# One of 34 gather rounds fetched row by row from the sync engine and ScalarE

**Profiler page.** One profiled execution on the slowest core, in us unless ns is written; L12 is line 12 of the kernel. 1 busy time (PEld: TensorE's weight loads), 2 busy tenths in 40 slices (PEclk: granted clock), 3 DMA queues, 4 the chain that ended last, 5 costly groups with the idle time before them and its releaser, 6 DMA issues. The chain is left out here.

```text
span 1312.3 us, 10134 instructions
## 1 busy us (share of the span) xinstructions
PE 345.6 (26%) x1853; PEld 234.7 (18%) x1853; DVE 801.0 (61%) x1640; ACT 153.2 (12%) x450; POOL 811.5 (62%) x851
## 2 busy tenths in 40 slices
PE   4834434312121212121212121212111111112296
PEld 3623322201010101010101010101010110101274
DVE  6999998755454555555555555555555555556375
ACT  2422221000000000000000000000000000000066
POOL 2000000777777777777777777777777777777574
PEclk9967675555555555555555555555555555555599
DMA  4511101566666666666666666665666666666456
GB/s 128 163 40 40 39 20 56 183 213 207 222 202 226 194 228 208 218 201 221 211 211 211 219 203 220 202 223 199 228 200 220 206 218 213 210 216 208 140 173 191
DMA packets 80142, 240.44 MB, mean 183 GB/s; under 512 B 17999, under 2 KB 25534, under 8 KB 80126
## 3 DMA queue, kind: packets, MB, share of 16 engines
q0 software_dynamic: 39984, 109.24, 28.9%
q1 hardware_dynamic: 40142, 131.03, 27.4%
HBM read 124.24 MB, written 115.95 MB: 183 GB/s over the span
## 5 line engine op out<-in xcount | busy, mean ns | idle before, releaser
L404 POOL DMA_INDIRECT ring<-h_rows,nbr_now x782 | 755.8, 966 | 447.2 <-issue 237.9
L940 DVE SCALAR_TENSOR_TENSOR runmax<-runmax,same_now,ring 128x256 f32<-128x256 f32 x782 | 381.4, 488 | 441.2 <-DMA ring<-h_rows,nbr_now 419.7
L556 PE MATMUL tp<-hot_i,hot_p 128*128 128x50 bf16 x782 | 40.9, 219 | 721.8 <-DVE hot_i L917 721.8
L556 PEld LDWEIGHTS tp<-hot_i,hot_p 128*128 128x128 bf16 x782 | 34.8, 119 | 754.0 <-DVE hot_i L917 754.0
L915 DVE TENSOR_TENSOR hot_p<-bp,node_p 128x2176 bf16<-128x2176 f32 x46 | 111.4, 2421 | 4.9 <-issue 4.3
L534 PE MATMUL mm_ps<-w_cat,xt 128*125 128x256 f32 x200 | 103.5, 671 | 22.9 <-ACT xt L457 22.9
L741 DVE TENSOR_TENSOR ring<-ring 128x256 f32<-128x256 f32 (+5 forms) x238 | 106.3, 447 | 3.5
L742 DVE TENSOR_TENSOR ring<-ring 128x256 f32<-128x256 f32 (+5 forms) x238 | 105.4, 443 | 0.0
L457 ACT COPY xt<-xt_ps 128x250 f32<-128x250 f32 x150 | 54.5, 368 | 365.9 <-PE xt_ps L428 316.6
L650 ACT COPY nbr_now<-nbr 128x17 int32 (+1 forms) x46 | 9.4, 207 | 545.2 <-DVE runmax L940 545.0
L534 PEld LDWEIGHTS mm_ps<-w_cat,xt 128*125 128x125 f32 x200 | 57.8, 320 | 52.0 <-ACT xt L457 42.5
(11 more groups left out here) (120 smaller groups left out, 338.2 us busy)
## 6 DMA issues: line engine op xcount, KB each, us to landing
running_max<-runmax SPq DMA_DIRECT2D x92, 640.0 KB
running_max<-runmax SPq DMA_DIRECT2D x46, 512.0 KB
running_max<-runmax SPq DMA_DIRECT2D x46, 384.0 KB, 3.1
ring<-h_rows,nbr_now POOLq DMA_INDIRECT x782, 3.0
x_again<-in_x SPq DMA_DIRECT2D x50, 125.0 KB
runmax<-in_x SPq DMA_DIRECT2D x10, 560.0 KB
h_rows<-runmax SPq DMA_DIRECT2D x10, 560.0 KB
out_y<-base SPq DMA_DIRECT2D x10, 560.0 KB
```

What stands on the lines that cost most here:

```text
L404: pool.indirect_dma_start(ring[:, h * HR + r, :], None, h_dram, bass.IndirectOffsetOnAxis(ap=nbr_now[:, h, r:r + 1], axis=0)).then_inc(s_r ...
L556: ins = pe.matmul(cnt_ps, hot_p[:, h, r, :], hot_i[:, h, r, :], start=False, stop=False, skip_group_check=True)
L940: dve.scalar_tensor_tensor(out=runmax[:, slot, :], in0=runmax[:, slot - 1 if slot else 2 * HR - 1, :], scalar=same_now[:, h, r:r + 1], in1 ...
```

**Timings so far.**

| what | before |
|---|---|
| median of 3 runs | 1315.1 us (1314.11 to 1316.46) |
| profiled execution, time / span | 1314.15 us / 1312.3 us |
| GpSimd busy, 851 instructions | 811.5 us (62%) |
| VectorE busy, 1640 instructions | 801.0 us (61%) |
| ScalarE busy, 450 instructions | 153.2 us (12%) |
| gathers of the loop, 782 on GpSimd | 755.8 us busy, 447.2 us idle before them |
| transfers of the software queue | 109.24 MB, 28.9% of 16 engines' span |
| transfers of the hardware queue | 131.03 MB, 27.4% of 16 engines' span |

**Computes.**

```python
neighbors = input_matrix[edge_trg]                                   # 100,000 edges, 6,250 nodes, 256 columns
neighbors_repr = jax.nn.relu(neighbors @ fc_w + fc_b)
aggregated = jax.ops.segment_max(neighbors_repr, edge_src, num_segments=n_nodes)
aggregated = jnp.maximum(aggregated, 0.0)
concat = jnp.concatenate([input_matrix, aggregated], axis=1)
y = concat @ weights_matrix
x = _layernorm(x + y)
```

**Patch.** The last round of each body (slot 33 of `ring`) is no longer gathered by GpSimd. Its 128 row numbers per body are brought into one partition ahead of the loop: VectorE copies every 34th column of the indices, TensorE transposes it, ScalarE copies it out as integers, and a transfer lays it out as one row (`hw_list`). In the loop the sync engine fetches 64 of the 128 rows and ScalarE the other 64, in eights: an eight's numbers are loaded into registers, and each row is then one transfer of 1 KB whose source address comes from a register. ScalarE issues 32 between a half's base tile and the staging of the next body's indices; the sync engine issues an eight ahead of each store. VectorE waits for both lots ahead of the body's last round. After the loop, one wait of GpSimd stands ahead of the gather of `first_rows` and no longer behind it.

```diff
--- before.py
+++ after.py
@@ -62,6 +62,9 @@
 
 BIAS_ROWS = (0, 32, 64)
 BIAS_K = 96
+
+HW_ROWS = P // 2
+HW_LOAD = 8
 
 
 C_ID, C_TRI, C_IOTA, C_SIGN, C_ROW, C_ONE = 0, P, 2 * P, 3 * P, 3 * P + 8, 4 * P
@@ -113,6 +116,9 @@
         same_now = sb("same_now", [P, 2, HR], F32)
         hot_p = sb("hot_p", [P, 2, HR, P], BF16)
         hot_i = sb("hot_i", [P, 2, HR, NT], BF16)
+        hw_cols = sb("hw_cols", [P, BODIES], F32)
+        hw_t = sb("hw_t", [BODIES, P], I32)
+        hw_list = sb("hw_list", [1, BODIES * P], I32)
         col = sb("col", [P, 16], F32)
         first_at = sb("first_at", [P, 1], I32)
         node_at = sb("node_at", [P, NT], I32)
@@ -159,6 +165,7 @@
         wrow_ps = bp[:, HALF:HALF + P]
         iota_ps = bp[:, D:D + P]
         carry_ps = xt_ps[:, 0, 0:D]
+        hw_ps = bp[0:BODIES, HALF:HALF + P]
 
         y_ps = [mm_ps[:, 0, 0:D], mm_ps[:, 1, 0:D], bp[:, 0:D], bp[:, HALF:HALF + D], tp[:, 0:D]]
 
@@ -203,6 +210,11 @@
         s_srt = sem("sorted_loaded")
         s_dec = sem("decoded")
         s_staged = sem("halves_staged")
+        s_hw_cols = sem("row_columns_copied")
+        s_hw_turned = sem("row_columns_transposed")
+        s_hw_t = sem("row_columns_as_integers")
+        s_hw_list = sem("row_list_stored")
+        s_hw_rows = [sem(f"rows_fetched_one_by_one_{q}") for q in range(2)]
         s_same = sem("first_marks_staged")
         s_pool = sem("pool_halves")
         s_rows = [[sem(f"rows_{h}_{g}") for g in range(len(GROUPS_OF_ROUNDS))] for h in range(2)]
@@ -273,6 +285,16 @@
         SAME_DECODED = 6
         DECODED = 19 + LATE
 
+        def fetch_rows(engine, which, i, q, part):
+            n = HW_ROWS // 8
+            first = q * HW_ROWS + part * n
+            _, nodes = nc.values_load_multi_w_load_instructions(
+                hw_list[0:1, bass.ds(i * P + first, n)], engines=[which], min_val=0, max_val=NODES - 1,
+                skip_runtime_bounds_check_because="the sort's keys hold destination nodes in these bits")
+            for k, node in enumerate(nodes):
+                engine.dma_start(ring[first + k:first + k + 1, 2 * HR - 1, :],
+                                 h_dram[bass.ds(node, 1), :]).then_inc(s_hw_rows[q], 16)
+
         block = ctx.enter_context(nc.Block())
 
         @block.sync
@@ -331,12 +353,16 @@
                 sp.wait_ge(s_b_turned, n - 1)
                 load_x_again(n, n % 2)
 
+            sp.wait_ge(s_hw_t, 1)
+            sp.dma_start(hw_list[:, :].rearrange("a (i p) -> a i p", p=P), hw_t[:, :]).then_inc(s_hw_list, 16)
+            sp.wait_ge(s_hw_list, 16)
             with sp.Fori(0, BODIES) as i:
                 for h in range(2):
 
                     sp.wait_ge(s_b_turned, AHEAD + 2 * i + h - 1)
                     load_x_again(AHEAD + 2 * i + h, h)
-                    for rounds in GROUPS_OF_ROUNDS:
+                    for g, rounds in enumerate(GROUPS_OF_ROUNDS):
+                        fetch_rows(sp, mybir.EngineType.SP, i, 0, len(GROUPS_OF_ROUNDS) * h + g)
                         a, e = rounds.start, rounds.stop
                         stored = s_tab[h] if e < HR else s_tab_end[h]
                         sp.wait_ge(s_acc, 1 + 2 * HR * i + HR * h + e)
@@ -400,7 +426,7 @@
                     pool.wait_ge(s_staged, 2 * i + h + 1)
                     pool.sem_inc(s_pool, 1)
                     for g, rounds in enumerate(GROUPS_OF_ROUNDS):
-                        for r in rounds:
+                        for r in rounds[0:len(rounds) - (h == 1 and rounds.stop == HR)]:
                             pool.indirect_dma_start(
                                 ring[:, h * HR + r, :], None, h_dram,
                                 bass.IndirectOffsetOnAxis(ap=nbr_now[:, h, r:r + 1], axis=0)).then_inc(s_rows[h][g], 16)
@@ -409,10 +435,10 @@
             for h in range(2):
                 pool.wait_ge(s_tab[h], 16 + 16 * (len(GROUPS_OF_ROUNDS) - 1) * BODIES)
             pool.wait_ge(s_tab_end[0], 16 + 16 * BODIES)
+            pool.wait_ge(s_tab_end[1], 16 + 16 * BODIES)
             pool.indirect_dma_start(first_rows, None, table[0:FIX0, :],
                                     bass.IndirectOffsetOnAxis(ap=first_at[:, :], axis=0)).then_inc(s_first, 16)
 
-            pool.wait_ge(s_tab_end[1], 16 + 16 * BODIES)
             pool.wait_ge(s_cnt, CNT_DONE)
             pool.wait_ge(s_fix_st, 16)
             for t in range(NT):
@@ -543,8 +569,11 @@
                 product_base(n, n % 2)
 
 
+            pe.wait_ge(s_hw_cols, 1)
+            pe.transpose(hw_ps, hw_cols[:, :], ident).then_inc(s_hw_turned, 1)
             pe.wait_ge(s_consts, 32)
             pe.wait_ge(s_fix, 1)
+            pe.wait_ge(s_hw_t, 1)
             pe.matmul(wrow_ps, ones, w_diag[:, :], start=True, stop=True).then_inc(s_zt, 1)
 
 
@@ -665,17 +694,28 @@
                 stage_neighbours(h, h * HR).then_inc(s_staged, 1)
             for n in range(2, AHEAD):
                 base_tile(n, n % 2)
+            act.wait_ge(s_hw_turned, 1)
+            act.copy(hw_t[:, :], hw_ps).then_inc(s_hw_t, 1)
             act.wait_ge(s_dec, SAME_DECODED)
             for h in range(2):
                 stage_same(h, h * HR).then_inc(s_same, 1)
+            def fetch_half(i, h):
+                act.wait_ge(s_acc, 1 + 2 * HR * i + h * HR)
+                for part in range(4 * h, 4 * h + 4):
+                    fetch_rows(act, mybir.EngineType.Activation, i, 1, part)
+
+            act.wait_ge(s_hw_list, 16)
             with act.Fori(0, BODIES - 1) as i:
                 for h in range(2):
                     base_tile(AHEAD + 2 * i + h, h)
+                    fetch_half(i, h)
 
                     act.wait_ge(s_acc, 1 + 2 * HR * i + (h + 1) * HR)
                     stage_neighbours(h, 2 * HR * (i + 1) + h * HR)
                     stage_same(h, 2 * HR * (i + 1) + h * HR).then_inc(s_staged, 1)
 
+            for h in range(2):
+                fetch_half(BODIES - 1, h)
             for h in range(2):
                 base_tile(NT - 2 + h, h)
 
@@ -843,6 +883,7 @@
             dve.wait_ge(s_srt, 32)
             link(dve.tensor_scalar(seg[:, :], bits, DST_BITS, None, ALU.logical_shift_right))
             link(dve.tensor_scalar(nbr[:, 2 * HR:], bits[:, 2 * HR + 1:], (1 << DST_BITS) - 1, None, ALU.bitwise_and))
+            dve.tensor_copy(hw_cols[:, :], nbr[:, :].rearrange("p (i r) -> p i r", r=2 * HR)[:, :, 2 * HR - 1]).then_inc(s_hw_cols, 1)
             link(dve.tensor_tensor(same[:, :], seg[:, 1:], seg[:, 0:ROUNDS], ALU.is_equal))
             link(dve.tensor_copy(col[:, CONT:CONT + 1], same[:, 0:1]))
             link(dve.memset(same[:, 0:1], 0.0))
@@ -932,8 +973,12 @@
                             if last:
 
                                 one_hots(i, 1)
-                    dve.wait_ge(s_rows[h][g], 16 * len(rounds) * i + 16 * len(rounds))
+                    gathered = len(rounds) - (h == 1 and rounds.stop == HR)
+                    dve.wait_ge(s_rows[h][g], 16 * gathered * i + 16 * gathered)
                     for r in rounds:
+                        if r == HR - 1 and h == 1:
+                            for q in range(2):
+                                dve.wait_ge(s_hw_rows[q], 16 * HW_ROWS * i + 16 * HW_ROWS)
 
                         dve.wait_ge(s_acc, t0 + r + 1)
                         slot = h * HR + r
```

**Predicted.** The prediction took GpSimd's gathers to bound the loop, with ScalarE's cycle staying under 41.9 us per body. Its sum was 1315 - 29 + 3 = 1289 us, range 1283 to 1365.

**Effect.** Run time went up by 12.4%.

| what | before | after |
|---|---|---|
| median | 1315.78 us (4 runs) | 1479.99 us (4 runs, 1477.84 to 1481.11) |
| ratio, 95% interval | | 1.1244 [1.1229, 1.126] |
| profiled execution, time / span | 1314.15 / 1312.3 us | 1477.84 / 1475.6 us |
| GpSimd busy | 811.5 us (62%) | 793.6 us (54%) |
| VectorE busy | 801.0 us (61%) | 796.2 us (54%) |

What follows compares the result with a forecast made beforehand.

Steps and rivals of the forecast that it cites:

- GpSimd sets the pace, and 33 gathers take 41.9 us per body, which saves 29 us less some 3 us at the end: GpSimd's loop gathers: one per 1.27 us, 33 instead of 34 per body; 29 us saved, some 3 us lost once.
- ScalarE's cycle is 15.5 us plus 64 issues: ScalarE in each loop body: cycle of 15.5 us + 64 t, t per issue, claimed to stay under GpSimd's 41.9 us.
- the 15.5 us: ScalarE's cycle without issues: 9.0 us to a base tile's end, 3.0 us base tile, 3.5 us landing and a round.
- An issue with its loading of registers takes 0.39 us, an estimate: Each single-row issue on ScalarE: 0.31 us for the transfer, put at 0.39 us with the loading of registers.
- 0.31 us per transfer: One-row transfer time read from the earlier profile, claimed alike for a fixed address and a register address.
- the limit: Time per issue, 0.41 us, under which ScalarE's cycle was claimed to stay below GpSimd's 41.9 us.
- The sync engine has more room: Sync engine in the loop: claimed to have more room than ScalarE for its rows; no size given.
- The way to the slower side, 0.45 us per issue and 1343 us: ScalarE's register work makes its cycle 44.3 us against 43.2; loop grows 25 us, about 1343 us; slower given 0.41.

**Why the prediction was wrong.**

The main cause: beside the rest of their work, the sync engine and ScalarE cannot issue 64 rows each per body in the 41.9 us that GpSimd needs for 33 gathers, because each eight rows first cost a load of row numbers into registers during which the engine issues nothing. With the numbers worked out from the loop's counter instead of loaded (other rows, the same number of one-row transfers) the kernel took 1328.8 us instead of 1480.0. Measured each against the kernel before on its chip, that is 15.2 us above it instead of 164.2: the loads make 149.0 us.

- *GpSimd sets the pace, and 33 gathers take 41.9 us per body, which saves 29 us less some 3 us at the end.* This held. With no single rows at all the kernel took 1289.6 us, 24.0 us below the kernel before (27.3 us of the gathers' stretch, less some 3 us), and the predicted time was 1289 us. The saving was there, but the loop had another bound.
- *ScalarE's cycle is 15.5 us plus 64 issues.* The form was right. In the body read from the trace the rows took 34.2 us (17.4 + 16.8) from the end of a base tile to the last issue, 0.53 us each, and 15.5 + 34.2 = 49.7 us stands against 50.0 us measured. That the 15.5 us came out so well is partly luck: the first base tile ended after 8.0 us instead of 9.0 and the next body began 2.1 us after the last issue instead of 3.5, while 2.1 us of waiting for x and 0.5 us of staging were not in the sum.
- *An issue with its loading of registers takes 0.39 us, an estimate.* This step failed. It started from 0.31 us per transfer and allowed 0.08 us per row for register work. The 0.31 us for a register address was not a single row's, but that of a load of 125 KB of x by the sync engine; in the same trace the register instructions ahead of such a load take 0.05 and 0.03 us, just these 0.08, so nothing was left for bringing the numbers into registers. The transfer with its register operations repeats every 0.37 us on ScalarE, near enough, but a load of eight numbers takes another 0.85 us there (median) and 1.40 us on the sync engine, and the first transfer after it 0.45 instead of 0.21 us. No row of the profile before had shown such a load, so the term was a guess, and the forecast hung on it: the limit was 0.41 us and the measured value 0.53.
- *The sync engine has more room.* No sum stood behind this step, and it was wrong too, for the same term. With ScalarE's rows left out and the sync engine's kept the kernel took 1424.1 us. Eight rows with their load and a store cost the sync engine about 5.7 us (start to start, 818.26 to 824.09 and 824.09 to 829.70), and a body has eight such lots: 46 us, above 41.9 us, before its two loads of x.
- *The way to the slower side, 0.45 us per issue and 1343 us.* This named the right engine and the right mechanism, and with 0.53 us in place of 0.45 its own sum would have given 15.5 + 33.9 = 49.4 us per body and about 1315 + 23 x 6.2 + 3 = 1461 us.

The two engines' losses do not add. With ScalarE's rows alone the kernel took 1475.4 us, with the sync engine's alone 1424.1 us, with both 1480.0 us. In the body read, the sync engine issues the load of x for the second half's base tile only 23.7 us into the body (816.46 against 792.77), and ScalarE, otherwise done with the first half, waits 2.1 us for it: a second path, in this body a little longer than ScalarE's own. Moving that load to the head of the body gave only 8.5 us (155.7 us above the kernel before in place of 164.2). With row numbers loaded sixteen at a time the kernel was no faster (1483.9 us): the sync engine's loads took as long in sum, and on ScalarE the 3.3 us per body that the loads gave back went into longer transfers, for a reason that the runs don't show. What remains without the loads of numbers, 39.2 us above the kernel without single rows, goes with ScalarE's 0.41 us per row and the same late x (2.5 us of waiting in the body read, without which ScalarE's cycle of 43.6 us would be under GpSimd's 41.9, an estimate); how it divides between the two was not run.

**What to carry to other kernels.**

Before work is handed from a busy engine to idle queues, add up the serial time of the new issuer, with the loading of addresses into registers in it, and compare it with the period of the loop; an engine that shows 12% busy can still have no room, since issuing, register loads and waits do not count as busy. Look also at what else stands in the new issuer's program order: the stores, the loads of x and the staging queued behind the rows here, and GpSimd, which had never waited in the loop, ended up waiting for that staging. If a term in such a sum has no row in the profile, the range must be as wide as that ignorance.

**What the runs showed of the hardware.**

- Loading row numbers from a tile in SBUF into registers is slow and grows with their count: on ScalarE 0.85 us for eight and 1.21 us for sixteen (medians), on the sync engine 1.40 and 2.77 us. The same instruction was 1.7 to 2.3 times as long on the sync engine, but the shortest ones were alike (0.72 and 0.69 us for eight, 1.19 and 1.16 for sixteen); what makes the others longer the runs don't show. The Trainium skill ("DMA: Bandwidth & Descriptors", section "Latency and other measured facts") gives a floor of about 600 ns for such a load; the shortest here took 694 ns, which agrees, and the medians show that the floor is no price to plan with.
- A one-row transfer of 1 KB held the issuing engine for 0.21 us (ScalarE) and 0.23 us (sync engine) once one followed the other, and with its register operations it repeated every 0.37 and 0.41 us. The Trainium skill ("DMA: Bandwidth & Descriptors", section "Issuing engines are not separate DMA queues") says that issuing from several engines only saves the time that a sequencer takes to initiate a transfer, usually small beside the transfer itself. For rows of 1 KB the trace shows another weight: the last row still landed 1.57 us after its issue, but 64 issues stand one behind the other, and their issuing with its loads took 34.2 us of a 50.0 us body, while ScalarE's 1,472 rows moved 1.51 MB and took 0.4% of the 16 DMA engines' span.
